# Pair products on one core: another order of tiles, x loaded by single pairs, smaller first loads on two queues, and four products of zeros ahead of the first

## The chip, the core and the metric

The kernel runs on one core of a Trainium2 chip. A core has five engines with an instruction stream each: TensorE (PE in the profile), VectorE (DVE), ScalarE (ACT), GpSimd (POOL) and SyncE (SP), whose stream here only issues loads. They meet through semaphores alone. The metric is the device time of one execution in microseconds, the median of several runs. The span of a profile is the time from the first instruction to the last; the device time of the same execution lies about 1.9 us above it.

## The reference

`x` is 2048 x 40 x 64 in float32 (batch, node, feature) and `param` is 64 x 780 x 64: a 64 x 64 matrix for each of the 780 pairs of nodes i < j. For each batch row and each pair the output is one number, p W q:

```python
p = inputs[:, rowidx]
q = inputs[:, colidx]
out = jnp.einsum('bie,fie,bif->bi', p, param, q)
return out[:, None, :]
```

## The kernel before, in words

**Chunks, tiles and slots.** The batch is cut into 4 chunks of 512. In a chunk the 780 pairs of nodes are cut into 105 tiles, listed in `CHUNK`; `ALL` is this list four times over, 420 tiles. The 40 nodes are ten quads of four nodes (`q`, `m`) and twenty "pairs" of two neighbouring nodes (rows of x on 128 partitions, 64 features each). A `fold` tile (a, m) joins pair a with quad m; it takes two slots, the low and the high half of the features. There are 90 in a chunk. An `own` tile (d, k) holds pairs of nodes inside the eight nodes d; it takes one slot, and there are 15 in a chunk. So a chunk has 195 slots and the program 780.

**One slot.** PE multiplies the weights of the slot (`wT`) with x of a pair (`moving`): two matmuls of 64 rows on the two halves of the array, at the same time, into one of the four positions of PSUM (`ps`, `RING = 4`). Each appears as two matmul records in the profile, so a slot is four records. DVE then multiplies the position with x of the other nodes (`product`, line 235: from `mult` for a fold, from `xo` for an own tile) into `low` or `high`. This frees the position. For a fold POOL adds `high` to `low` (line 257).

**Sums.** After the tiles PE sums over the partitions of each tile's `low` with 0/1 matrices (`pick4`, `pick2`): one step `sums(g)` for each group of `TILES = 4` tiles, eight matmuls, sixteen records. It takes one of the same four PSUM positions, which ACT then copies to `o_blk` and stores. There are 105 such steps. `pe_order` puts the sums of group g at the first end of a tile that is at least `LAG = 10` slots behind the group's last slot. A position p is written when the work in position p - 4 has been read, whether it was a slot or sums (`wait_position_free`). So the row of slots on PE is cut into runs by the sums, and the order of the tiles alone sets how long each run is.

**Order of tiles.** For each quad q: its own tiles, then its folds with all quads m < q. Two or three own tiles can follow each other, and late in a chunk 18 folds do.

**Loads.** SP issues all loads in the order of first use: `moving` by quads (512 KB), `mult` by quads (512 KB), `xo` by own tiles (512 KB), `wT` by groups of five slots (320 KB). A load waits on SP until its buffer is free, and all later loads wait behind it.

Of the kernel before, what the change touches and what calls it, by code (L numbers as in the profile page):

```python
# [16 lines left out]

P = 128  # L20
N = 40
E = 64
NQ = N // 4
BATCH = 2048
CH = 512
# [1 line left out]
RING = 4  # L27
GROUP = 5
WSLOTS = 6
MOVING = 4  # L30
MULT = 18
LOW = 14
HIGH = 4
TILES = 4
LAG = 10
OWN = 4
OUTS = 4


def chunk_tiles():  # L40

    out = []
    for q in range(NQ):
        out += [("own", q // 2, 1), ("own", q // 2, 2)] if q % 2 else [("own", q // 2, 0)]
        for m in range(q):
            out += [("fold", 2 * q, m), ("fold", 2 * q + 1, m)]
    return out


CHUNK = chunk_tiles()  # L50
# [12 lines left out]
OWN_EDGES = [[(0, (1, 3)), (1, (2, 3))],  # L63
             [(6, (7, 4)), (7, (5, 4))],
             [(2, (0, 3)), (5, (6, 4))]]


def pe_order():
# [33 lines left out]
def build(nc, xv, xm, xd, w, out):  # L102
    with ExitStack() as ctx:  # L103
# [3 lines left out]
        def sem(name):  # L107
            return ctx.enter_context(nc.semaphore(name))

        moving = sb("moving", [P, MOVING, 2, CH])  # L110
        mult = sb("mult", [P, MULT, 2, CH])
        xo = sb("xo", [P, OWN, 2, CH])
        wT = sb("wT", [P, WSLOTS, GROUP * P])
        low = sb("low", [P, LOW, 2, CH])
        high = sb("high", [P, HIGH, 2, CH])
        o_blk = sb("o_blk", [P, OUTS, CH])
        pick4 = sb("pick4", [P, 64])
        pick2 = sb("pick2", [P, 64])

        ps = ctx.enter_context(nc.psum_tensor("ps", [P, RING, 2, CH], F32))  # L120

        const_zero = sem("const_zero")
        const_ready = sem("const_ready")
        moving_ready = [sem(f"moving_ready{i}") for i in range(MOVING)]
        mult_ready = [sem(f"mult_ready{i}") for i in range(MULT)]
        own_ready = [sem(f"own_ready{i}") for i in range(OWN)]
# [5 lines left out]
        sums_out = sem("sums_out")  # L132
        stored = [sem(f"stored{i}") for i in range(OUTS)]

        def quad_no(ch, q):
            return ch * NQ + q

        def mult_no(ch, q):
            return ch * (NQ - 1) + q
# [2 lines left out]
            return ch * (NQ // 2 * 3) + 3 * d + k  # L142

        def moving_of(ch, pair):
            return moving[:, quad_no(ch, pair // 2) % MOVING, pair % 2, :]

        def ps_slot(v):
            return ps[:, SLOT_AT[v] % RING, :, :]
# [6 lines left out]
        @block.tensor  # L155
        def _(pe):
            def wait_position_free(p):
                if p >= RING:
                    what, i = ORDER[p - RING]
                    pe.wait_ge(prod_ready if what == "slot" else sums_out, i + 1)  # L160

            def wait_w(v):
                if v % GROUP == 0:
                    g = v // GROUP
                    pe.wait_ge(w_ready[g % WSLOTS], 16 * (g // WSLOTS + 1))

            def slot(v, x_low, x_high):
                wait_w(v)
                wait_position_free(SLOT_AT[v])
                for u, x_pair in enumerate((x_low, x_high)):  # L170
                    rows = slice(64 * u, 64 * u + 64)
                    mm = pe.matmul(ps_slot(v)[:, u, :], wT[rows, v // GROUP % WSLOTS, v % GROUP * P:v % GROUP * P + P],  # L172
                                   x_pair[rows, :], start=True, stop=True)
                mm.then_inc(t_ready, 1)

            def sums(g):
                first, end = g * TILES, (g + 1) * TILES
                pe.wait_ge(prod_ready, FIRST_SLOT[end])
                pe.wait_ge(fold_ready, FOLDS[end])
                wait_position_free(SUMS_AT[g])  # L180
                for j in range(first, end):
                    s = (j - first) // 2
                    pick = pick4 if NSLOT[j] == 2 else pick2
                    for u in range(2):
                        q = 2 * (j % 2) + u
                        mm = pe.matmul(ps_sums(g)[32 * q:32 * q + 32, :], pick[:, 32 - 4 * s:64 - 4 * s], low[:, j % LOW, u, :],  # L186
                                       start=s == 0, stop=s == TILES // 2 - 1)
                mm.then_inc(sums_done, 1)

            def wait_moving(ch, q):  # L190
                n = quad_no(ch, q)
                pe.wait_ge(moving_ready[n % MOVING], 16 * (n // MOVING + 1))

            pe.wait_ge(const_ready, 6)
            g = 0
            for j, (ch, (kind, a, b)) in enumerate(ALL):
                v = FIRST_SLOT[j]
                if kind == "fold":
                    slot(v, moving_of(ch, a), moving_of(ch, a))
                    slot(v + 1, moving_of(ch, a), moving_of(ch, a))  # L200
                elif b == 0:
                    wait_moving(ch, 2 * a)
                    slot(v, moving_of(ch, 4 * a), moving_of(ch, 4 * a))
                elif b == 1:
                    wait_moving(ch, 2 * a + 1)
                    slot(v, moving_of(ch, 4 * a + 3), moving_of(ch, 4 * a + 3))
                else:
                    slot(v, moving_of(ch, 4 * a + 1), moving_of(ch, 4 * a + 2))
                if g < NGROUPS and SUMS_AT[g] == SLOT_AT[FIRST_SLOT[j + 1] - 1] + 1:
                    sums(g)  # L210
                    g += 1
            while g < NGROUPS:
                sums(g)
                g += 1

        @block.vector
        def _(dve):
            dve.memset(pick4[:, :], 0.0).then_inc(const_zero, 1)  # L218
            dve.memset(pick2[:, :], 0.0).then_inc(const_zero, 1)  # L219
            dve.wait_ge(const_zero, 2)  # L220
            for r in range(4):
                dve.memset(pick4[32 * r:32 * r + 32, 32 + r:33 + r], 1.0).then_inc(const_ready, 1)  # L222
            for t in range(2):
                dve.memset(pick2[64 * t:64 * t + 64, 32 + t:33 + t], 1.0).then_inc(const_ready, 1)  # L224

            def twice(row):
                return row.unsqueeze(1).broadcast_to([P, 2, CH])

            def wait_low_free(j):
                if j >= LOW:  # L230
                    dve.wait_ge(sums_done, (j - LOW) // TILES + 1)

            def product(v, to, by):
                dve.wait_ge(t_ready, v + 1)  # L234
                dve.tensor_tensor(to, ps_slot(v), by, ALU.mult).then_inc(prod_ready, 1)  # L235

            for j, (ch, (kind, a, b)) in enumerate(ALL):
                v, f = FIRST_SLOT[j], FOLDS[j]
                wait_low_free(j)
                if kind == "own":  # L240
                    n = own_no(ch, a, b)
                    dve.wait_ge(own_ready[n % OWN], 16 * (n // OWN + 1))
                    product(v, low[:, j % LOW, :, :], xo[:, n % OWN, :, :])
                else:
                    n = mult_no(ch, b)
                    dve.wait_ge(mult_ready[n % MULT], 16 * (n // MULT + 1))
                    product(v, low[:, j % LOW, :, :], twice(mult[:, n % MULT, 0, :]))
                    if f >= HIGH:
                        dve.wait_ge(fold_ready, f - HIGH + 1)
                    product(v + 1, high[:, f % HIGH, :, :], twice(mult[:, n % MULT, 1, :]))  # L250

# [7 lines left out]

        @block.scalar  # L260
        def _(act):
            for g in range(NGROUPS):
                act.wait_ge(sums_done, g + 1)
                if g >= OUTS:
# [6 lines left out]

        @block.sync
        def _(sp):
            def load_moving(ch, q):
                n = quad_no(ch, q)
                if n >= MOVING:
                    pch, pq = divmod(n - MOVING, NQ)
                    last = ("own", pq // 2, 2) if pq % 2 == 0 else ("fold", 2 * pq + 1, pq - 1)
                    sp.wait_ge(t_ready, FIRST_SLOT[tile_no(pch, last) + 1])
                sp.dma_start(moving[:, n % MOVING, :, :], xv[ch, q]).then_inc(moving_ready[n % MOVING], 16)  # L280

            def load_mult(ch, q):
                n = mult_no(ch, q)
                if n >= MULT:
                    pch, pq = divmod(n - MULT, NQ - 1)
                    end = tile_no(pch, ("fold", 2 * NQ - 1, pq)) + 1
                    sp.wait_ge(prod_ready, FIRST_SLOT[end])
                sp.dma_start(mult[:, n % MULT, :, :], xm[ch, q]).then_inc(mult_ready[n % MULT], 16)  # L288

            def load_own(ch, d, k):  # L290
                n = own_no(ch, d, k)
# [5 lines left out]
            def load_w(g):  # L297
                if g >= WSLOTS:
                    sp.wait_ge(t_ready, GROUP * (g - WSLOTS + 1))
                sp.dma_start(wT[:, g % WSLOTS, :], w[g % NGH]).then_inc(w_ready[g % WSLOTS], 16)  # L300

            for j, (ch, (kind, a, b)) in enumerate(ALL):
                if kind == "own" and b < 2:
                    load_moving(ch, 2 * a + b)
                for v in range(FIRST_SLOT[j], FIRST_SLOT[j + 1]):
                    if v % GROUP == 0:
                        load_w(v // GROUP)
                if kind == "own":
                    load_own(ch, a, b)
                    if b != 1 and 2 * a + b // 2 < NQ - 1:  # L310
                        load_mult(ch, 2 * a + b // 2)


# [44 lines left out]
```

## Time and profile before

| | before |
|---|---|
| device time, 3 runs | 920.11 us (919.71 to 921.31) |
| the profiled execution: device time, span | 919.36 us, 917.5 us |
| PE busy | 899.3 us, 98% |
| DVE busy | 886.5 us, 97% |
| POOL busy | 838.8 us, 91% |
| ACT busy | 64.0 us, 7% |

Times in rows are microseconds from the start of the span. A row of the timeline gives the start, the busy time, the engine, the line, the operation with output and inputs, how many such instructions were merged, and in brackets how long the engine had been idle and what ended that. PEld is the weight load ahead of matmuls. DVE's instructions are pipelined: each is shown 1.21 long, yet they start 1.13 apart, so a pause between two starts is 0.08 longer than the idle time shown.

### The profile page before, as it was taken

What the parts mean: (1) busy time and instruction counts of PE and PEld (TensorE: products, weight loads), DVE (VectorE), ACT (ScalarE), POOL (GpSimd) and SP (SyncE); (2) the same over time, 40 slices, a digit from 0 to 9 for tenths busy, and PEclk for the clock granted to TensorE, in tenths of its full rate; (3) what the DMA queues carried; (4) which work ended last, traced back from release to release, by engine and by line L of the source; (5) the groups of instructions that cost most, each with busy time, mean ns of one, the idle gap of its engine ahead of it and who ended that gap; (6) DMA issues with size and microseconds to landing.
All of it is one profiled execution on the core that took longest, in us unless ns stands there. A gap on an engine that the chain in (4) does not pass through costs nothing.

```text
span 917.5 us, 12452 instructions
## 1 busy us (share of the span) xinstructions
PE 899.3 (98%) x4800; PEld 339.5 (37%) x4800; DVE 886.5 (97%) x788; ACT 64.0 (7%) x106; POOL 838.8 (91%) x364
## 2 busy tenths in 40 slices
PE   6999999999999999999999999999999999999996
PEld 2333333333333333333333333333333333333332
DVE  5999999999999999999999999999999999999995
ACT  0000000000000000000000000000000000000000
POOL 2899999999889999999978999999997999999997
PEclk9999999999999999999999999999999999999998
DMA  9843342437654524424675454342657435424210
GB/s 358 315 160 130 134 158 84 149 126 288 241 194 156 179 81 165 154 94 149 239 260 184 156 178 137 111 161 84 231 189 279 167 129 180 153 92 149 93 49 34
DMA packets 57225, 150.75 MB, mean 164 GB/s; under 512 B 6352, under 2 KB 6352, under 8 KB 57168
## 3 DMA queue, kind: packets, MB, share of 16 engines
q1 hardware_dynamic: 42048, 122.44, 38.6%
q10 hardware_dynamic: 15120, 27.53, 8.1%
q8 instruction: 38, 0.62, 0.3%
q14 instruction: 19, 0.16, 0.0%
HBM read 122.42 MB, written 27.53 MB: 163 GB/s over the span
## 4 chain that ended last, share of the span: by engine, by line
PE 98%; DMA 1%; issue 1%; DVE 0%; SPq 0%; DVEq 0%; ACT 0%
PE ps L172 76%; PE ps L186 22%; DMA moving<-xv 1%; DVE high L235 0%; DVEq L103 0%; ACT o_blk L266 0%; SPq L288 0%; SPq L295 0%; SPq L300 0%; SPq L280 0%; DVEq L234 0%
## 5 line engine op out<-in xcount | busy, mean ns | idle before, releaser
L257 POOL TENSOR_TENSOR low<-low,high 128x1024 f32<-128x1024 f32 x360 | 838.6, 2371 | 72.2 <-DVE high L235 71.9
L172 PE MATMUL ps<-moving,wT 64*128 64x512 f32 x3120 | 705.9, 600 | 8.1 <-DMA wT<-w 5.2
L172 PEld LDWEIGHTS ps<-moving,wT 64*128 64x128 f32 x3120 | 290.1, 187 | 424.1 <-issue 277.7
L235 DVE TENSOR_TENSOR low<-ps,mult 128x1024 f32<-128x1024 f32 x360 | 436.3, 1212 | 9.7 <-PE ps L172 9.5
L235 DVE TENSOR_TENSOR high<-ps,mult 128x1024 f32<-128x1024 f32 x360 | 435.9, 1211 | 0.0
L186 PE MATMUL ps<-low,pick 128*32 128x512 f32 x1680 | 203.1, 600 | 7.0 <-issue 4.1
L266 ACT ACTIVATE o_blk<-ps 128x512 f32<-128x512 f32 x105 | 62.7, 597 | 850.3 <-PE ps L186 850.3
L186 PEld LDWEIGHTS ps<-low,pick 128*32 128x32 f32 x1680 | 49.4, 109 | 149.0 <-DVE low L235 79.7
L235 DVE TENSOR_TENSOR low<-ps,xo 128x1024 f32<-128x1024 f32 x60 | 71.1, 1212 | 10.9 <-PE ps L172 10.9
L266 ACT ACT_TABLE_LOAD x1 | 1.3, 1283 | 0.7 <-PEq L342 0.7
L218 DVE MEMSET pick<- 128x64 f32 x1 | 0.1, 112 | 0.8 <-PEq L342 0.8
L222 DVE MEMSET pick<- 32x1 f32 x4 | 0.2, 59 | 0.2
L342 POOL MEMSET const-float32-0.0<- 128x1 f32 x1 | 0.1, 98 | 0.2 <-issue 0.2
L224 DVE MEMSET pick<- 64x1 f32 x2 | 0.1, 59 | 0.1
L219 DVE MEMSET pick<- 128x64 f32 x1 | 0.1, 112 | 0.0
L342 POOL MEMSET const-bfloat16-1.0<- 128x1 bf16 x1 | 0.1, 102 | 0.0
L342 POOL MEMSET const-uint8-127<- 128x1 uint8 x1 | 0.1, 101 | 0.0
L342 POOL MEMSET const-float32-1.0<- 128x1 f32 x1 | 0.1, 98 | 0.0
## 6 DMA issues: line engine op xcount, KB each, us to landing
wT<-w SPq DMA_DIRECT2D x156, 320.0 KB, 3.0
xo<-xd SPq DMA_DIRECT2D x60, 512.0 KB, 6.2
out<-o_blk ACTq DMA_DIRECT2D x105, 256.0 KB, 2.1
moving<-xv SPq DMA_DIRECT2D x40, 512.0 KB, 4.5
mult<-xm SPq DMA_DIRECT2D x36, 512.0 KB, 7.3
```

The source lines that it names most:

```text
L172: mm = pe.matmul(ps_slot(v)[:, u, :], wT[rows, v // GROUP % WSLOTS, v % GROUP * P:v % GROUP * P + P], x_pair[rows, :], start=True, stop=True)
L186: mm = pe.matmul(ps_sums(g)[32 * q:32 * q + 32, :], pick[:, 32 - 4 * s:64 - 4 * s], low[:, j % LOW, u, :], start=s == 0, stop=s == TILES / ...
L218: dve.memset(pick4[:, :], 0.0).then_inc(const_zero, 1)
L219: dve.memset(pick2[:, :], 0.0).then_inc(const_zero, 1)
L222: dve.memset(pick4[32 * r:32 * r + 32, 32 + r:33 + r], 1.0).then_inc(const_ready, 1)
L224: dve.memset(pick2[64 * t:64 * t + 64, 32 + t:33 + t], 1.0).then_inc(const_ready, 1)
L235: dve.tensor_tensor(to, ps_slot(v), by, ALU.mult).then_inc(prod_ready, 1)
L257: pool.tensor_tensor(low[:, j % LOW, :, :], low[:, j % LOW, :, :], high[:, FOLDS[j] % HIGH, :, :], ALU.add).then_inc(fold_ready, 1)
L266: act.activation(o_blk[:, g % OUTS, :], ps_sums(g), ACT.Copy).then_inc(sums_out, 1)
L342: nc = bacc.Bacc("TRN2", target_bir_lowering=False, num_devices=1)
```

## The change

1. **Order of tiles.** The folds of a chunk come first in the old order among themselves, with one own tile after every six folds; the last two own tiles come at the end of the chunk. The weights are laid out in the new order.
2. **x by pairs.** `moving` holds 14 single pairs (256 KB each) in place of 4 quads, loaded in the order of first use. `MULT` falls from 18 to 13, which is room for it.
3. **First loads.** The first pair and the high half of the first `mult` are issued from ACT's queue; SP issues the weights of the first two slots (128 KB), the low half of `mult`, and then the rest of the first weight group.
4. **Products of zeros.** PE starts with `WARM = 4` matmuls of 128 rows and 256 columns on zeros, which wait for one memset only.
5. **Last sums.** The last `sums` waits tile by tile, not for the whole group.

```diff
+WARM = 4
-MOVING = 4
-MULT = 18
+MOVING = 14
+MULT = 13
...
-    out = []
-    for q in range(NQ):
-        out += [("own", q // 2, 1), ("own", q // 2, 2)] if q % 2 else [("own", q // 2, 0)]
-        for m in range(q):
-            out += [("fold", 2 * q, m), ("fold", 2 * q + 1, m)]
-    return out
+    folds = [("fold", 2 * q + a, m) for q in range(1, NQ) for m in range(q) for a in range(2)]
+    own = [("own", d, k) for d in range(NQ // 2) for k in range(3)]
+    out = []
+    for i, tile in enumerate(folds):
+        out.append(tile)
+        if i % 6 == 5 and len(own) > 2:
+            out.append(own.pop(0))
+    return out + own
...
-                pe.wait_ge(prod_ready, FIRST_SLOT[end])
-                pe.wait_ge(fold_ready, FOLDS[end])
                 wait_position_free(SUMS_AT[g])
+                if g < NGROUPS - 1:
+                    pe.wait_ge(prod_ready, FIRST_SLOT[end])
+                    pe.wait_ge(fold_ready, FOLDS[end])
                 for j in range(first, end):
+                    if g == NGROUPS - 1:
+                        pe.wait_ge(prod_ready, FIRST_SLOT[j + 1])
+                        pe.wait_ge(fold_ready, FOLDS[j + 1])
...
+            pe.wait_ge(warm_ready, 1)
+            for _ in range(WARM):
+                pe.matmul(ps[:, RING - 1, 1, 0:256], zeros[:, :], zeros[:, 0:1].broadcast_to([P, 256]),
+                          start=True, stop=True)
...
+            act.dma_start(moving[:, 0, :], xv[0, PAIRS[0]]).then_inc(moving_ready[0], 16)
+            act.dma_start(mult[:, 0, 1, :], xm[0, 0, :, 1, :]).then_inc(mult_ready[0], 16)
...
+            sp.dma_start(wT[:, 0, 0:2 * P], w[0, :, 0:2 * P]).then_inc(w_first, 16)
```

PE at the start of the program, before: slots (line 172, two matmuls each) and sums (line 186, eight).

```order
L172 MATMUL ps<-moving,wT 128x512 x32
L186 MATMUL ps<-low,pick 32x512 x8
L172 MATMUL ps<-moving,wT 128x512 x12
L186 MATMUL ps<-low,pick 32x512 x8
L172 MATMUL ps<-moving,wT 128x512 x12
L186 MATMUL ps<-low,pick 32x512 x8
L172 MATMUL ps<-moving,wT 128x512 x18
```

PE at the same place in the changed kernel: slots have line 196, sums line 214, the products of zeros line 224.

```order
L224 MATMUL ps<-zeros 128x256 x4
L196 MATMUL ps<-moving,wT 128x512 x38
L214 MATMUL ps<-low,pick 32x512 x8
L196 MATMUL ps<-moving,wT 128x512 x12
L214 MATMUL ps<-low,pick 32x512 x8
L196 MATMUL ps<-moving,wT 128x512 x18
L214 MATMUL ps<-low,pick 32x512 x8
L196 MATMUL ps<-moving,wT 128x512 x14
```

The products of zeros stand first, and runs of 16, 6, 6, 9 slots become runs of 19, 6, 9, 7. Over the whole program the runs between sums are, before: 2 of five slots, 31 of six (the last run of all is one), 4 of seven, 54 of eight, 12 of nine, and the first of 16; after: 29 of six, 26 of seven, 22 of eight, 25 of nine, the first of 19, and the last of four.

DVE at the end of the program, before: the last folds, each with a product into `low` and one into `high`.

```order
L235 TENSOR_TENSOR low<-ps,mult 128x1024
L235 TENSOR_TENSOR high<-ps,mult 128x1024
L235 TENSOR_TENSOR low<-ps,mult 128x1024
L235 TENSOR_TENSOR high<-ps,mult 128x1024
L235 TENSOR_TENSOR low<-ps,mult 128x1024
L235 TENSOR_TENSOR high<-ps,mult 128x1024
```

DVE at the end of the changed kernel (line 263 is the same product).

```order
L263 TENSOR_TENSOR low<-ps,mult 128x1024
L263 TENSOR_TENSOR high<-ps,mult 128x1024
L263 TENSOR_TENSOR low<-ps,mult 128x1024
L263 TENSOR_TENSOR high<-ps,mult 128x1024
L263 TENSOR_TENSOR low<-ps,xo 128x1024 x2
```

The last two products now belong to own tiles, which need no addition on POOL; the last product into `high` stands two places earlier.

SP at the start, before:

```order
L280 DMA moving<-xv 128x1024
L300 DMA wT<-w 128x640
L295 DMA xo<-xd 128x1024
L288 DMA mult<-xm 128x1024
L280 DMA moving<-xv 128x1024
```

SP at the start of the changed kernel:

```order
L341 DMA wT<-w 128x256
L325 DMA mult<-xm 128x512
L351 DMA wT<-w 128x384
L316 DMA moving<-xv 128x512 x2
L339 DMA wT<-w 128x640
L316 DMA moving<-xv 128x512
L327 DMA mult<-xm 128x1024
```

What stands ahead of the second tile's slots shrinks from 2368 KB to 1344 KB, with the 512 KB on ACT's queue counted.

## Rows read from the trace of the kernel before

**Rows 1.** The page, busy time of PE.

```profile
PE 899.3 (98%) x4800; PEld 339.5 (37%) x4800; DVE 886.5 (97%) x788; ACT 64.0 (7%) x106; POOL 838.8 (91%) x364
```

**Rows 2.** Busy time by stretch: stretch, length, each engine busy (count), PEclk, DMA share, GB/s.

```profile
14.99:908.17 893.18, 889.01 (x4768) 336.14 (x4764) 882.26 (x777) 62.13 (x104) 835.50 (x359) 1.00 0.47 163
```

**Rows 3.** Timeline of DVE around sums that follow six slots.

```profile
172.76 1.21 DVE L235 TENSOR_TENSOR high<-ps,mult 128x1024 f32<-128x1024 f32 x1
174.26 1.22 DVE L235 TENSOR_TENSOR low<-ps,mult 128x1024 f32<-128x1024 f32 x1 [0.30 <-PE ps L172]
```

**Rows 4.** Chain that ended last, 165 to 191 us: start, length, what.

```profile
165.85 5.35 PE ps L172 x24
171.20 1.85 PE ps L186 x16
173.06 7.07 PE ps L172 x32
...
180.16 1.92 PE ps L186 x16
...
189.21 1.92 PE ps L186 x16
```

**Rows 5.** The same chain: runs of five and of seven slots.

```profile
466.29 4.49 PE ps L172 x20
...
488.87 6.21 PE ps L172 x28
```

**Rows 6.** Timeline of DVE behind a run of five (473.85) and of seven (498.14).

```profile
473.85 1.23 DVE L235 TENSOR_TENSOR low<-ps,mult 128x1024 f32<-128x1024 f32 x1 [0.57 <-PE ps L172]
...
496.89 1.21 DVE L235 TENSOR_TENSOR high<-ps,mult 128x1024 f32<-128x1024 f32 x1
498.14 1.22 DVE L235 TENSOR_TENSOR low<-ps,mult 128x1024 f32<-128x1024 f32 x1
```

**Rows 7.** Timeline of the first 15 us.

```profile
0.82 0.11 DVE L218 MEMSET pick<- 128x64 f32 x1 [0.82 <-PEq L342]
...
5.25 2.08 PE L172 MATMUL ps<-moving,wT 64*128 64x512 f32 x4 [5.25 <-DMA wT<-w]
...
9.85 16.69 PE L172 MATMUL ps<-moving,wT 64*128 64x512 f32 x60 [2.53 <-DMA moving<-xv]
...
13.43 0.34 PEld L172 LDWEIGHTS ps<-moving,wT 64*128 64x128 f32 x2 [0.51 <-issue]
...
14.28 0.19 PEld L172 LDWEIGHTS ps<-moving,wT 64*128 64x128 f32 x2 [0.51 <-issue]
...
14.99 1.23 DVE L235 TENSOR_TENSOR low<-ps,mult 128x1024 f32<-128x1024 f32 x1
```

**Rows 8.** Busy time by stretch, the first 9 us; GB/s is the last column.

```profile
0.00:2.00 2.00, 0.00 (x0) 0.00 (x0) 0.54 (x8) 1.26 (x1) 0.20 (x4) 1.00 0.14 31
2.00:4.00 2.00, 0.00 (x0) 0.00 (x0) 0.00 (x0) 0.02 (x1) 0.00 (x0) 1.00 0.94 329
4.00:7.00 3.00, 1.75 (x4) 0.53 (x4) 0.00 (x0) 0.00 (x0) 0.00 (x0) 1.00 0.99 319
7.00:9.00 2.00, 0.33 (x2) 0.00 (x0) 1.22 (x1) 0.00 (x0) 0.00 (x0) 1.00 1.03 414
```

**Rows 9.** Waits of SP's queue, 20 to 905 us: in total, times, longest.

```profile
SPq L300 <- PE ps L172: 691.5, 143, 6.7
```

**Rows 10.** Timeline of the last 23 us.

```profile
894.93 16.29 POOL L257 TENSOR_TENSOR low<-low,high 128x1024 f32<-128x1024 f32 x7
...
905.33 1.92 PE L186 MATMUL ps<-low,pick 128*32 128x512 f32 x16
...
906.95 1.21 DVE L235 TENSOR_TENSOR high<-ps,mult 128x1024 f32<-128x1024 f32 x1
...
911.32 3.06 PE L186 MATMUL ps<-low,pick 128*32 128x512 f32 x16 [4.07 <-issue]
...
914.43 0.60 ACT L266 ACTIVATE o_blk<-ps 128x512 f32<-128x512 f32 x1 [6.51 <-PE ps L186]
```

More of the change, by code:

```diff
@@ L65, with pairs_of @@
              [(2, (0, 3)), (5, (6, 4))]]
+def pairs_of(tile):
+    kind, a, b = tile
+    return (a, a) if kind == "fold" else [(4 * a, 4 * a), (4 * a + 3, 4 * a + 3), (4 * a + 1, 4 * a + 2)][b]
+PAIRS = list(dict.fromkeys(pair for tile in CHUNK for pair in pairs_of(tile)))
+LAST_TILE = {pair: j for j, tile in enumerate(CHUNK) for pair in pairs_of(tile)}
+NP = len(PAIRS)
 def pe_order():
@@ L108, in sem @@
             return ctx.enter_context(nc.semaphore(name))
-        moving = sb("moving", [P, MOVING, 2, CH])
+        moving = sb("moving", [P, MOVING, CH])
         mult = sb("mult", [P, MULT, 2, CH])
@@ L116, in build @@
         o_blk = sb("o_blk", [P, OUTS, CH])
+        zeros = sb("zeros", [P, P])
         pick4 = sb("pick4", [P, 64])
@@ L120, in build @@
         ps = ctx.enter_context(nc.psum_tensor("ps", [P, RING, 2, CH], F32))
+        warm_ready = sem("warm_ready")
         const_zero = sem("const_zero")
         const_ready = sem("const_ready")
+        w_first = sem("w_first")
+        mult_first = sem("mult_first")
         moving_ready = [sem(f"moving_ready{i}") for i in range(MOVING)]
@@ L133, in build, with pair_no @@
         stored = [sem(f"stored{i}") for i in range(OUTS)]
-        def quad_no(ch, q):
-            return ch * NQ + q
+        def pair_no(ch, pair):
+            return ch * NP + PAIRS.index(pair)
         def mult_no(ch, q):
@@ L144, in moving_of @@
         def moving_of(ch, pair):
-            return moving[:, quad_no(ch, pair // 2) % MOVING, pair % 2, :]
+            return moving[:, pair_no(ch, pair) % MOVING, :]
         def ps_slot(v):
@@ L162, in wait_w, with slot @@
             def wait_w(v):
-                if v % GROUP == 0:
+                if v == 0:
+                    pe.wait_ge(w_first, 16)
+                elif v == 2:
+                    pe.wait_ge(w_ready[0], 16)
+                elif v % GROUP == 0:
                     g = v // GROUP
                     pe.wait_ge(w_ready[g % WSLOTS], 16 * (g // WSLOTS + 1))
-            def slot(v, x_low, x_high):
+            def slot(v, ch, pairs):
                 wait_w(v)
                 wait_position_free(SLOT_AT[v])
-                for u, x_pair in enumerate((x_low, x_high)):
+                for u in range(2):
                     rows = slice(64 * u, 64 * u + 64)
                     mm = pe.matmul(ps_slot(v)[:, u, :], wT[rows, v // GROUP % WSLOTS, v % GROUP * P:v % GROUP * P + P],
-                                   x_pair[rows, :], start=True, stop=True)
+                                   moving_of(ch, pairs[u])[rows, :], start=True, stop=True)
                 mm.then_inc(t_ready, 1)
@@ L188, in sums, with wait_moving @@
                 mm.then_inc(sums_done, 1)
-            def wait_moving(ch, q):
-                n = quad_no(ch, q)
+            def wait_moving(ch, pair):
+                n = pair_no(ch, pair)
                 pe.wait_ge(moving_ready[n % MOVING], 16 * (n // MOVING + 1))
+            pe.wait_ge(warm_ready, 1)
+            for _ in range(WARM):
+                pe.matmul(ps[:, RING - 1, 1, 0:256], zeros[:, :], zeros[:, 0:1].broadcast_to([P, 256]),
+                          start=True, stop=True)
             pe.wait_ge(const_ready, 6)
             g = 0
[L196 to L208, printed above, removed]
+            seen = set()
+            for j, (ch, tile) in enumerate(ALL):
+                for pair in pairs_of(tile):
+                    if (ch, pair) not in seen:
+                        wait_moving(ch, pair)
+                    seen.add((ch, pair))
+                for v in range(FIRST_SLOT[j], FIRST_SLOT[j + 1]):
+                    slot(v, ch, pairs_of(tile))
                 if g < NGROUPS and SUMS_AT[g] == SLOT_AT[FIRST_SLOT[j + 1] - 1] + 1:
@@ L217, in _ @@
         def _(dve):
+            dve.memset(zeros[:, :], 0.0).then_inc(warm_ready, 1)
             dve.memset(pick4[:, :], 0.0).then_inc(const_zero, 1)
@@ L245, in _ @@
                     n = mult_no(ch, b)
-                    dve.wait_ge(mult_ready[n % MULT], 16 * (n // MULT + 1))
+                    if j == 0:
+                        dve.wait_ge(mult_first, 16)
+                    else:
+                        dve.wait_ge(mult_ready[n % MULT], 16 * (n // MULT + 1))
                     product(v, low[:, j % LOW, :, :], twice(mult[:, n % MULT, 0, :]))
+                    if j == 0:
+                        dve.wait_ge(mult_ready[0], 16)
                     if f >= HIGH:
@@ L273, in _, with load_moving @@
         def _(sp):
-            def load_moving(ch, q):
-                n = quad_no(ch, q)
+            def load_moving(ch, pair):
+                n = pair_no(ch, pair)
+                if n == 0:
+                    return
                 if n >= MOVING:
[L277 to L280, printed above, removed]
+                    pch, i = divmod(n - MOVING, NP)
+                    sp.wait_ge(t_ready, FIRST_SLOT[pch * NT + LAST_TILE[PAIRS[i]] + 1])
+                sp.dma_start(moving[:, n % MOVING, :], xv[ch, pair]).then_inc(moving_ready[n % MOVING], 16)
             def load_mult(ch, q):
@@ L287, in load_mult @@
                     sp.wait_ge(prod_ready, FIRST_SLOT[end])
-                sp.dma_start(mult[:, n % MULT, :, :], xm[ch, q]).then_inc(mult_ready[n % MULT], 16)
+                if n == 0:
+                    sp.dma_start(mult[:, 0, 0, :], xm[ch, q, :, 0, :]).then_inc(mult_first, 16)
+                else:
+                    sp.dma_start(mult[:, n % MULT, :, :], xm[ch, q]).then_inc(mult_ready[n % MULT], 16)
             def load_own(ch, d, k):
@@ L300, in load_w @@
                 sp.dma_start(wT[:, g % WSLOTS, :], w[g % NGH]).then_inc(w_ready[g % WSLOTS], 16)
+            sp.dma_start(wT[:, 0, 0:2 * P], w[0, :, 0:2 * P]).then_inc(w_first, 16)
+            seen = set()
             for j, (ch, (kind, a, b)) in enumerate(ALL):
-                if kind == "own" and b < 2:
-                    load_moving(ch, 2 * a + b)
+                for pair in pairs_of((kind, a, b)):
+                    if (ch, pair) not in seen:
+                        load_moving(ch, pair)
+                    seen.add((ch, pair))
+                if kind == "fold" and a == 2 * b + 2:
+                    load_mult(ch, b)
+                if j == 0:
+                    sp.dma_start(wT[:, 0, 2 * P:], w[0, :, 2 * P:]).then_inc(w_ready[0], 16)
                 for v in range(FIRST_SLOT[j], FIRST_SLOT[j + 1]):
-                    if v % GROUP == 0:
+                    if v > 0 and v % GROUP == 0:
                         load_w(v // GROUP)
@@ L309, in _ @@
                     load_own(ch, a, b)
-                    if b != 1 and 2 * a + b // 2 < NQ - 1:
-                        load_mult(ch, 2 * a + b // 2)
 def kernel(r_inputs, L0_rec_param):
@@ L320 @@
     x_t = x.reshape(CHUNKS, CH, NQ, 4, E).transpose(0, 2, 3, 4, 1)
-    xv_in = np.ascontiguousarray(x_t.reshape(CHUNKS, NQ, 2, P, CH).transpose(0, 1, 3, 2, 4))
+    xv_in = np.ascontiguousarray(x_t.reshape(CHUNKS, N // 2, P, CH))
     halves = x_t.reshape(CHUNKS, NQ, 4, 2, E // 2, CH)[:, :NQ - 1]
```

## Prediction, on record before the result was known

> **What bounds the kernel now.** I read the page first: PE is busy 98% of the span [rows 1]. That could end the search, but busy matmuls are not yet a bound, and DVE stands at 97%. So I asked for the middle of the program alone. From the fourth product to the end of the last, DVE does 777 products in 893.18 us [rows 2]. Where it isn't held up DVE takes 1.131 for a product: 189.21 - 180.16 = 9.05 for eight [rows 4]. 777 x 1.131 is 878.8. So DVE is paused for 14.4 us in the middle; the other 24.3 of the span's 917.5 lie at the two ends. These three sums are all that can be gained.
>
> **Who holds up DVE.** The timeline shows the pause: a product starts at 172.76, the next at 174.26, 1.50 later, released by PE [rows 3]. That is 1.50 - 1.13 = 0.37 to 0.38 lost. The chain around it shows why. A run of six slots takes 5.35 and the sums behind it 1.85, together 7.20, while DVE would need 6 x 1.131 = 6.79 [rows 4]. A run of eight between sums at 180.16 and 189.21 takes 9.05 = 8 x 1.131: here DVE sets the pace and PE waits for a PSUM position [rows 4]. So the kernel stands on an edge: DVE bounds it in runs of eight and more, PE in shorter ones, because the sums (1.85) cost PE time in which DVE gets nothing. The four positions don't carry the lead of a long run over to a short one: the run of six above stood behind a run of eight and still lost all but 0.03 of its 0.41. Prices by the length of a run: five slots, 4.49 + 1.85 = 6.34 against 5.65 [rows 5], and a pause of 0.57 + 0.08 = 0.65 [rows 6]; six, 0.38; seven, 6.21 + 1.85 = 8.06 against 7.92 [rows 5], and 498.14 - 496.89 - 1.13 = 0.12 [rows 6]; eight nothing, and so nine.
>
> **Term 1, the middle.** With these prices the runs of before (the last run of all has no successor and is left out) give 30 x 0.38 + 4 x 0.12 + 2 x 0.65 = 13.2 of the 14.4 measured, so the prices hold. The new order spreads the own tiles, but the rule for the sums then makes runs of six and nine where one would think of seven and eight. After: 29 x 0.38 + 26 x 0.12 = 14.1. The middle gets 0.9 **slower**, not faster. Bounds: sevens between nines may cost nothing (29 x 0.38 = 11.0, a gain of 2.2, if a nine's lead were carried over, which the rows speak against); or a seven behind a six may cost as much per run as 0.20 (16.2, a loss of 3.0). I take +0.9.
>
> The loads don't change this. SP's queue spends 691.5 us of the middle waiting for PE to free weight buffers [rows 9]: it is far ahead, six groups of five slots, about 28 us at 1.13 a slot. `MULT` 13 and `MOVING` 14 take the room to run ahead from about two chunks of `mult` to one and a half; the order of reuse leaves each load over 20 us. I take 0. If a load were late, all of `wT` would stand behind it and PE would stop: that is a rival below. POOL needs 16.29 / 7 = 2.33 for a fold [rows 10], DVE 2.26 for its two products; an own tile after six folds gives it 1.13 free against 6 x 0.07 = 0.4 of arrears, so POOL is covered.
>
> **Term 2, the start.** Before, the fourth product starts at 14.99 [rows 7]; carried back three steps DVE's clock starts at 14.99 - 3.39 = 11.6. Two things made it so late. The second slot waited for its quad of x until 9.85, and from there PE stepped in 0.85 (13.43 to 14.28) where eight slots in 7.07 are sixteen steps of 0.44 [rows 4, 7]: it ran at the lower of its two clocks, 1.2 GHz, until about 14.3, 4.4 after it had begun to run without a gap.
>
> After, first the loads. The bytes moved are 0.06 MB by 2.0, 0.72 by 4.0, 1.68 by 7.0 and 2.50 by 9.0 [rows 8]. Before, slot 0 needed 832 KB (0.85 MB, moved by 4.4) and started at 5.25, slot 1 needed 2368 KB (2.42 MB, by 8.8) and started at 9.85 [rows 7, 8]: a load is usable 0.8 to 1.0 after its bytes. Now slot 0 needs 384 KB (0.39 MB, moved by 3.0): usable at 4.0. The second tile needs 1344 KB (1.38 MB, by 6.1): usable at 7.0. Then the zeros. They start at about 1.1, after one memset [rows 7]. At the lower clock a step of 512 columns is 0.85, one of 256 columns 0.43, and a matmul is two steps: four matmuls, 3.4, end at 4.5 to 4.6. So PE, not the load, sets slot 0 at 4.6. Placing the rise of the clock as far behind the first matmul as before, it comes at 5.5: slot 0 takes 0.85 + 0.43, and as before DVE starts 0.35 later (the run at 173.06 has its first product at 174.26, 1.20 for 0.86 of matmul [rows 3, 4]). First product at 6.2. Slot 2 must then be ready for 8.5, so its data by 7.3; they are there at 7.0. Gain 11.6 - 6.2 = 5.4.
>
> Bounds: clock up at once, first product 5.7, gain 5.9. Zeros that also show their weight loads, 8 x 0.34 [rows 7]: slot 0 at 7.2, first product 8.4, gain 3.2. Zeros that do nothing for the clock: it rises at 9.0, three slots of 1.7 from 4.6, third product at 9.75, gain 4.1.
>
> The Trainium skill ("Trainium Kernel Development and Optimization", Key Constraints) says that DMAs from several issuing queues share the same 16 DMA engines and interleave, so that a second queue saves only issue time. By that, the first pair (256 KB) would finish when SP's queue has moved as much beside it, 512 KB in all, and slot 0's data would be usable at about 4.4, not 4.0. The sum would be the same, since 4.4 is still under 4.6.
>
> **Term 3, the end.** Before, the last product starts at 906.95 and is done at 908.16; POOL's last addition ends at 911.22, 3.06 later; the last sums run from 911.32 to 914.38, 3.06 long where 1.85 to 1.92 is usual, after 4.07 idle [rows 10]. So sums end 6.2 behind the last product. After, the last product into `high` is two products (2.26) earlier, so POOL ends 0.8 behind DVE, not 3.06. What is left of the sums then is six of eight matmuls, whose steps on the two column groups take turns: nearly a full 1.85, and at the full clock, since PE does other sums less than 2 us before. 0.8 + 0.1 + 1.85 = 2.75. Gain 6.2 - 2.75 = 3.5. Bounds: at the lower clock 1.2 less, 2.3; POOL without arrears 0.5 more, 4.0. The copy and the store behind it (917.5 - 914.43 = 3.1) stay.
>
> **Sum.** -5.4 + 0.9 - 3.5 = -8.0 on the profiled execution: 919.36 - 8.0 = 911.4, span 909.5. The median of the runs is 0.75 above that execution: 912.1.
>
> **Rivals.**
> - *The middle gains* (the interleaving does away with the pauses). If a nine's lead were carried through a six, most of the 14.4 would go: PE's own need in the middle, 103 sums of 1.85 and their runs, is then the floor, and some 10 us more come off: 902. For it: PE and DVE needs are within 1% of each other. Against: the six behind an eight lost its 0.38 all the same [rows 3, 4].
> - *The start gives less.* Zeros don't raise the clock or show their loads, or the second tile's pair comes late: gain 2 to 3.5 in place of 5.4, and with the dearer sevens 915.
> - *Slower: the clock stays low.* If four zeros and gaps between them and the first slots keep PE at 1.2 GHz, a slot costs 1.71 against DVE's 1.13, 0.34 lost for each us. It decides from 8.0 / 0.34 = 24 us: a clock that rises only after 28 us makes the kernel slower, at 40 us it is 924. Against: before, it rose at 14.3 despite a gap of 2.5.
> - *Slower: SP's queue blocks.* A `moving` or `mult` load waits for a buffer with `wT` behind it. Each of three chunk borders would have to lose 3 us, 921. Against: the lead of over 20 us.
> - *No effect:* the gains at the ends (8.9) eaten by sevens that cost as much as sixes (26 x 0.26 = 6.8 more): 918.9, just short of no change.
>
> **Chances.** Forecast 0.72; start gives less 0.10; middle gains 0.09; sevens as dear as sixes 0.04; the two slower ones 0.05. The measurement can tell about 0.2%, 1.8 us. Faster 0.92, same 0.04, slower 0.04. The range, 908.3 to 916.0, holds the forecast with the bounds of its terms (best -2.2 - 5.9 - 4.0 hardly come together) and the weaker start.
>
> **What would show it.** DVE's first product near 6.2 and no pause before the first sums. PE's steps down to 0.43 before 6. In the middle some 29 pauses of 0.30 idle and 26 of about 0.05, the stretch from the fourth product to the last 0.9 longer. POOL's last addition within 1 us of DVE's last product, and the last sums at 1.85 to 2. Wrong would be: long waits of PE for `moving` or `wT`, pauses that are missing behind sixes, or a pause behind every seven like that of a six.

## The result, and where the time came from

The changed kernel takes 907.95 us (907.44 to 908.52) against 920.09 in the same comparison, ratio 0.9867 with a 95% interval of 0.9851 to 0.9883: 12.1 us faster. The forecast was 912.1 with a range from 908.3 to 916.0. The sign and the two larger terms held; the time lies just under the range, because the middle of the program became faster where I had said slower.

The profiled execution took 908.52 (span 906.7), so between the two profiled executions the span fell by 10.8. The other 1.3 us of the medians' difference are the places of these two executions in their own groups: the one before lay 0.75 under its median, this one 0.57 over its own.

The middle, from the fourth product of DVE to the end of the last, in the changed kernel: busy time by stretch, columns as in [rows 2].

```profile
10.37:900.63 890.26, 889.74 (x4768) 330.48 (x4764) 882.77 (x778) 61.89 (x104) 838.18 (x360) 1.00 0.48 165
```

890.26 against 893.18 [rows 2]: the middle gained 2.9, and DVE is paused for 890.26 - 878.8 = 11.4 of it, not 14.4.

The start in the timeline of the changed kernel, which answers to [rows 7]:

```profile
0.83 0.17 DVE L245 MEMSET zeros<- 128x128 f32 x1 [0.83 <-PEq L387]
...
1.05 3.78 PE L224 MATMUL ps<-zeros 128*128 128x256 f32 x8 [1.05 <-DVE zeros L245]
...
4.76 15.49 PE L196 MATMUL ps<-moving,wT 64*128 64x512 f32 x58
...
5.78 0.34 PEld L196 LDWEIGHTS ps<-moving,wT 64*128 64x128 f32 x2 [0.51 <-issue]
...
6.63 0.25 PEld L196 LDWEIGHTS ps<-moving,wT 64*128 64x128 f32 x2 [0.51 <-issue]
...
6.97 1.23 DVE L263 TENSOR_TENSOR low<-ps,mult 128x1024 f32<-128x1024 f32 x1 [5.14 <-PE ps L196]
7.13 0.19 PEld L196 LDWEIGHTS ps<-moving,wT 64*128 64x128 f32 x2 [0.24 <-issue]
...
10.37 1.22 DVE L263 TENSOR_TENSOR high<-ps,mult 128x1024 f32<-128x1024 f32 x1
```

The zeros run from 1.05 to 4.8 and slot 0 starts at 4.76. Weight loads are 0.85 apart until 6.63, then 0.50 once and 0.43 from there: the granted clock went from 1.2 to 2.4 GHz at 6.75. From 6.97 DVE has no pause before the first sums. Carried back from the fourth product, DVE's clock starts at 10.37 - 3.39 = 6.98, not 11.6: 4.6 gained.

The end in the timeline of the changed kernel, which answers to [rows 10]:

```profile
898.27 2.77 PE L214 MATMUL ps<-low,pick 128*32 128x512 f32 x20
898.28 2.35 DVE L263 TENSOR_TENSOR low<-ps,xo 128x1024 f32<-128x1024 f32 x2
...
901.36 1.91 PE L214 MATMUL ps<-low,pick 128*32 128x512 f32 x12 [0.32 <-POOL low L290]
...
903.31 0.60 ACT L301 ACTIVATE o_blk<-ps 128x512 f32<-128x512 f32 x1 [2.45 <-PE ps L214]
```

DVE's last product is done at 900.63, POOL's last addition at 901.2, the sums at 903.27: 2.64 behind the last product, not 6.2. That is 3.6 gained. The store behind it took 0.3 more than before. 2.9 + 4.6 + 3.6 - 0.3 = 10.8.

**Where the middle differs.** These are three places of DVE's timeline in the changed kernel: behind a run of seven (70.65), of six that follows a seven (77.85), and of six that follows a nine (95.14).

```profile
69.50 1.22 DVE L263 TENSOR_TENSOR high<-ps,mult 128x1024 f32<-128x1024 f32 x1
70.65 1.23 DVE L263 TENSOR_TENSOR low<-ps,mult 128x1024 f32<-128x1024 f32 x1
...
77.85 1.23 DVE L263 TENSOR_TENSOR low<-ps,mult 128x1024 f32<-128x1024 f32 x1 [0.32 <-PE ps L196]
...
95.14 1.22 DVE L263 TENSOR_TENSOR low<-ps,xo 128x1024 f32<-128x1024 f32 x1 [0.23 <-PE ps L196]
```

The first two starts are 1.15 apart, a pause of 0.02 where a seven cost 0.12 before [rows 6]. The six behind a nine costs 0.23 + 0.08 = 0.31, not 0.38 [rows 3]. The six behind a seven still costs 0.32 + 0.08 = 0.40. So the price fell only where the run before had been long enough for PE to be waiting for a PSUM position. Means over all places of these kinds, from the starts of DVE's products:

| pause behind a run of ..., the run ahead of it | before | after |
|---|---|---|
| six, after eight or more | 0.39 (25) | 0.29 (16) |
| six, after seven | 0.42 (2) | 0.42 (13) |
| seven, after eight or more | 0.12 (3) | 0.03 (26) |
| eight and nine | 0.00 (66) | 0.01 (47) |

Next to this stands a second difference, in the gap between a product that frees a position and the sums that wait for it. Weight loads of the sums in the kernel before and in the changed one:

```profile
180.13 0.19 PEld L186 LDWEIGHTS ps<-low,pick 128*32 128x32 f32 x8 [0.83 <-DVE low L235]
...
182.01 0.30 PEld L172 LDWEIGHTS ps<-moving,wT 64*128 64x128 f32 x4 [0.84 <-DVE high L235]
```

```profile
41.19 1.22 DVE L263 TENSOR_TENSOR low<-ps,mult 128x1024 f32<-128x1024 f32 x1
...
42.45 0.16 PEld L214 LDWEIGHTS ps<-low,pick 128*32 128x32 f32 x8 [0.83 <-DVE low L263]
...
44.31 0.30 PEld L196 LDWEIGHTS ps<-moving,wT 64*128 64x128 f32 x4 [0.84 <-DVE high L263]
```

Before, the product ends at 180.01 and the sums start 0.115 later; the next slot follows 1.884 behind. After, the product ends at 42.40, the sums start 0.053 later and the next slot 1.854 behind. All 67 sums of before that start as soon as a product frees their position have the first numbers; in the changed kernel 48 start so, and they have the second (medians): 0.09 saved in each. (Another 20 of its sums start 0.20 behind the product; they follow 0.95 behind PE's weight load before them, so there PE's own work sets the start.) What stood in the diff for it is its fifth part, which I had read as a matter of the last sums alone: it also put the wait for the position ahead of the two others, in every sums.

The trace shows what this does. A weight load there carries one wait at most; further waits stand on a semaphore instruction of their own ahead of it, 0.051 long, which the views of the profile leave out. In both kernels the first weight load of the sums carries a wait on `prod_ready`, and the semaphore instruction lists `prod_ready, fold_ready` before and `fold_ready, prod_ready` after. The times tell which wait is where. Before, in all 67 sums, the semaphore instruction starts 0.039 after the product's end and takes 0.051, and the weight load starts 0.025 behind it: 0.115. So the wait for the position is on the semaphore instruction, and the weight load stands behind it with a wait long satisfied. After, in all 48, the semaphore instruction has run about 1.07 before the product ends; the weight load itself waits for the position, and starts 0.053 after the product. The first two weight loads of the sums also start 0.033 apart before and 0.007 after, which is nearly all of the other 0.03. In both programs it is the wait written first in the source that ends up on the weight load.

### The profile page after: what moved, and what is told of

Same layout as the page of the kernel before. It is cut to its first block, busy times and chain, and to the rows that moved or that the text cites. A ratio compares the mean times of both kernels' runs of the same rounds, so it can differ in the third digit from the quotient of the medians.

```text
span 906.7 us, 12548 instructions
## 1 busy us (share of the span) xinstructions
PE 901.4 (99%) x4808; PEld 336.3 (37%) x4808; DVE 886.8 (98%) x789; ACT 64.0 (7%) x106; POOL 839.9 (93%) x364
## 4 chain that ended last, share of the span: by engine, by line
PE 96%; POOL 3%; DVE 0%; POOLq 0%; issue 0%; ACT 0%; DVEq 0%
PE ps L196 75%; PE ps L214 21%; POOL low L290 3%; PE ps L224 0%; POOLq L119 0%; DVE low L263 0%; DVE high L263 0%; ACT o_blk L301 0%; DVE zeros L245 0%; DVEq L262 0%
## 5 line engine op out<-in xcount | busy, mean ns | idle before, releaser
L214 PEld LDWEIGHTS ps<-low,pick 128*32 128x32 f32 x1680 | 44.3, 109 | 145.3 <-DVE low L263 71.7
L224 PE MATMUL ps<-zeros 128*128 128x256 f32 x8 | 3.8, 654 | 1.1 <-DVE zeros L245 1.1
L224 PEld LDWEIGHTS ps<-zeros 128*128 128x128 f32 x8 | 2.5, 330 | 1.6 <-DVE zeros L245 1.1
```

The source lines that it names most:

```text
L224: pe.matmul(ps[:, RING - 1, 1, 0:256], zeros[:, :], zeros[:, 0:1].broadcast_to([P, 256]), start=True, stop=True)
```

## The experiments

**Theory A**: the order of the waits saves 0.09 wherever a product releases the sums, and that is the missing 3.8 us. **Rival B**: the new order of tiles does it, since long runs carry a lead.

**e1: the kernel before with the position's wait first.**

```diff
-                pe.wait_ge(prod_ready, FIRST_SLOT[end])
-                pe.wait_ge(fold_ready, FOLDS[end])
                 wait_position_free(SUMS_AT[g])
+                pe.wait_ge(prod_ready, FIRST_SLOT[end])
+                pe.wait_ge(fold_ready, FOLDS[end])
```

> The kernel before, with one edit: in sums the wait for a free PSUM position stands ahead of the waits for prod_ready and fold_ready, so that the first matmul waits in the order fold_ready, prod_ready. Theory A (the order of the waits is what made the middle faster than predicted): sums that a product releases start 0.05 after that product's end instead of 0.115 and last 1.854 instead of 1.884; pauses of DVE behind sixes that follow eights or nines fall from 0.39 to 0.29, behind sevens from 0.12 to 0.03; sum of pauses in the middle 14.3 - 25 x 0.10 - 3 x 0.09 = 11.5, device time 2.8 us below before. Rival B (the long runs of nine carry a lead over the sixes, so the order of tiles did it): no change, pauses 14.3.

918.13 us, ratio 0.9982 (0.9973 to 0.9991). The middle by stretch in e1:

```profile
15.09:905.79 890.70, 889.26 (x4768) 330.06 (x4764) 882.15 (x777) 62.09 (x104) 834.91 (x359) 1.00 0.47 163
```

The middle fell from 893.18 to 890.70, pauses from 14.3 to 11.8; sixes after eights and nines cost 0.30, the gap is 0.054. The timeline of e1 shows it at the place of [rows 3]:

```profile
173.85 1.23 DVE L235 TENSOR_TENSOR low<-ps,mult 128x1024 f32<-128x1024 f32 x1 [0.21 <-PE ps L172]
```

0.21 idle in place of 0.30. Theory A gets its number in the middle. The device time fell by 1.5, not 2.8: the profile shows 0.4 of the difference at the end, where PE's granted clock fell at 908.7, before the last sums began, and they ended 3.5 and not 3.2 behind POOL; the start was 0.1 later. The rest is between executions.

**e2: the changed kernel with the position's wait last.**

```diff
-                wait_position_free(SUMS_AT[g])
                 if g < NGROUPS - 1:
                     pe.wait_ge(prod_ready, FIRST_SLOT[end])
                     pe.wait_ge(fold_ready, FOLDS[end])
+                wait_position_free(SUMS_AT[g])
```

> The changed kernel, with the waits of sums in their old order (prod_ready and fold_ready first, the position last; the last sums still wait tile by tile). Theory A: the 68 sums that a product releases start 0.06 later and last 0.03 longer; DVE's pauses in the middle go from 11.4 back to 14.1 to 15.2, device time 3 to 4 us above the changed kernel. Rival B (order of tiles): no change.

911.59 us, ratio 0.9913 (0.99 to 0.9927), 3.6 above the changed kernel. The middle by stretch in e2:

```profile
9.76:903.61 893.85, 890.79 (x4770) 334.92 (x4766) 884.11 (x778) 61.79 (x104) 838.38 (x360) 1.00 0.49 165
```

893.85 against 890.26: 3.6, and pauses of 15.0. That is 0.7 more than the 14.3 of the kernel before, where the prediction's prices gave 0.9 more (14.1 against 13.2). With the waits as they were, the prediction's term 1 comes close. Of the sums 48 start with a product, not the 68 of my expectation, 0.116 after it.

**e5: the changed kernel with the old order of tiles** (`chunk_tiles` as before; the special first load goes by the number of the load instead of the tile).

> The changed kernel with the tile order of before (own tiles of a quad ahead of its folds) and all else of the change. Theory A (in the middle the order of tiles is worth next to nothing; it acts at the two ends): pauses of DVE in the middle about 11.8, as in the kernel before with the position's wait first, against 11.4. Start: the first three products need 512 KB of xo each, the fourth product waits for 3392 KB and starts at about 12 instead of 10.4. End: POOL's last addition ends 3.1 behind DVE's last product instead of 0.6, so the sums end about 1.5 to 2.3 later. Together 912, some 4 us above the changed kernel. Rival B (the interleaving itself shortens the middle): pauses well above 12, device time 915 or more.

914.67 us, ratio 0.9939 (0.9927 to 0.9952), 6.7 above the changed kernel. The middle by stretch in e5:

```profile
14.85:905.20 890.35, 889.85 (x4776) 330.54 (x4773) 882.27 (x777) 62.09 (x104) 834.69 (x359) 1.00 0.48 163
```

It is 890.35 with pauses of 11.5: the same as with the new order (890.26, 11.4). In the middle the new order is worth 0.1. At the ends it is worth the rest. The middle of e1, with the same order of tiles and of waits, is 0.35 longer; that is one single pause near 44, which is 0.82 in e1 and in the kernel before and 0.41 in e5. Some other edit of the change takes it away; which, no run shows. DVE's first products in e5:

```profile
7.60 1.23 DVE L261 TENSOR_TENSOR low<-ps,xo 128x1024 f32<-128x1024 f32 x1 [5.77 <-DMA xo<-xd]
10.47 1.23 DVE L261 TENSOR_TENSOR low<-ps,xo 128x1024 f32<-128x1024 f32 x1 [1.65 <-PE ps L194]
13.14 1.23 DVE L261 TENSOR_TENSOR low<-ps,xo 128x1024 f32<-128x1024 f32 x1 [1.44 <-PE ps L194]
14.85 1.23 DVE L261 TENSOR_TENSOR low<-ps,mult 128x1024 f32<-128x1024 f32 x1 [0.48 <-PE ps L194]
```

Each own tile brings 512 KB of `xo` and new pairs for a single product. The fourth product comes at 14.85, as late as in the kernel before (14.99 [rows 7]), and 2.8 later than I expected of e5: PE stood idle between its loads from 5.8 to 8.3 and fell back to 1.2 GHz (granted clock 2.4 GHz from 4.6, 1.2 from 8.0, 2.4 from 14.8), which my sum of bytes did not hold. So in this profile small loads, the second queue and the zeros alone bring next to nothing; they pay with folds in front. The end in e5:

```profile
903.98 1.22 DVE L261 TENSOR_TENSOR high<-ps,mult 128x1024 f32<-128x1024 f32 x1
...
908.50 1.05 PE L212 MATMUL ps<-low,pick 128*32 128x512 f32 x4 [1.25 <-POOL low L288]
```

The sums end 4.35 behind the last product, 1.7 more than in the changed kernel but 1.9 less than in the kernel before: with folds at the end the tile-by-tile wait does pay. 4.5 for the start, 0.1 for the middle and 1.7 for the end are 6.3 of the 6.7.

**e4: no products of zeros** (the loop taken out, its wait left in).

> The changed kernel without the four products of zeros (the memset and the wait for it stay). Theory A (the zeros bring the rise of the clock forward): slot 0 starts at about 4.0, when its loads are there, instead of 4.76; PE steps in 0.85 until about 9.8; the fourth product starts at about 11.0 instead of 10.37, device time 0.6 to 1.0 us more. Rival B (zeros do nothing for the clock): the rise stays near 6.8, the fourth product starts 0.4 to 0.8 earlier.

909.29 us, ratio 0.9888 (0.9874 to 0.9901), 1.3 above. The start in the timeline of e4:

```profile
4.45 9.77 PE L196 MATMUL ps<-moving,wT 64*128 64x512 f32 x30 [4.45 <-DMA moving<-xv]
...
9.70 0.37 PEld L196 LDWEIGHTS ps<-moving,wT 64*128 64x128 f32 x2 [0.48 <-issue]
10.05 1.23 DVE L260 TENSOR_TENSOR low<-ps,mult 128x1024 f32<-128x1024 f32 x1 [0.48 <-PE ps L196]
10.55 0.26 PEld L196 LDWEIGHTS ps<-moving,wT 64*128 64x128 f32 x2 [0.48 <-issue]
11.04 0.21 PEld L196 LDWEIGHTS ps<-moving,wT 64*128 64x128 f32 x2 [0.22 <-issue]
```

Loads are 0.85 apart until 10.55: the clock rises at 10.65, against 6.75 with zeros, and the fourth product comes at 11.25 instead of 10.37. This is theory A's case, 0.9 in the profile, from one profile without zeros; the medians, 1.3 apart, come from four executions each, and these just overlap (908.43 to 910.11 against 907.44 to 908.52). The Trainium skill says the same of the mechanism ("TensorE: Matmul & The Clock Gate", Part 1): the low clock is what PE has by default, and activity releases it. In these rows the clock is up at 6.75 with the zeros ahead and at 10.65 without, so products of zeros count as such activity here.

**e6: the last sums wait for the whole group** (the two waits inside the loop removed, the condition ahead of it too).

> The changed kernel with the last sums waiting for their whole group, as before, instead of tile by tile. Theory: the last sums then start when POOL's last addition is done and need 1.92 for all sixteen records, as twelve of them took 1.91 in the changed kernel: no change (within 0.2 us). Rival: the tile-by-tile wait brought part of the 3.6 us at the end; then 0.5 to 1 us more, above all if PE's clock falls in the longer idle time.

908.6 us, ratio 0.9877 (0.9863 to 0.989). The last sums in e6:

```profile
900.51 1.93 PE L210 MATMUL ps<-low,pick 128*32 128x512 f32 x16 [1.12 <-POOL low L286]
902.49 0.60 ACT L297 ACTIVATE o_blk<-ps 128x512 f32<-128x512 f32 x1 [2.44 <-PE ps L210]
```

They end 2.62 behind the last product, in the changed kernel 2.64: sixteen records in 1.93 where twelve took 1.91. With own tiles at the end the tile-by-tile wait brings nothing more; either of the two edits shortens the end, and the own tiles do all of it. The 0.6 us between the medians I don't hold for a loss: nothing up to the last sums shows it, the last store took 1.0 us longer to land.

**e7: all first loads from SP** (order: pair, first weights, low half and high half of `mult`).

> The changed kernel with all first loads issued from SP, in the order pair, first weights, low half and high half of mult. Theory (bytes and zeros set the start, not the issue): slot 0 still starts at about 4.8, the fourth product within 0.3 us of 10.37, device time within 0.5 us. Rival (the second queue matters): SP issues each load 0.47 us apart and the pair of the second tile is issued 0.9 later, so DVE pauses at the third product for up to 0.9.

908.48 us, ratio 0.9874 (0.9861 to 0.9888). The start in e7:

```profile
4.55 1.99 PE L196 MATMUL ps<-moving,wT 64*128 64x512 f32 x8
...
5.81 1.23 DVE L263 TENSOR_TENSOR low<-ps,mult 128x1024 f32<-128x1024 f32 x1 [3.98 <-PE ps L196]
...
8.28 0.30 PEld L196 LDWEIGHTS ps<-moving,wT 64*128 64x128 f32 x4 [2.57 <-DMA moving<-xv]
...
9.53 1.22 DVE L263 TENSOR_TENSOR low<-ps,mult 128x1024 f32<-128x1024 f32 x1 [1.36 <-PE ps L196]
```

The clock was up by 4.55 in this execution, so the first product came at 5.81. Then the pair of the second tile, issued at 3.05 instead of 2.12, was usable at 8.28, and DVE paused for 1.36. In e6, whose start is that of the changed kernel, that pair was usable at 6.82 and DVE did not pause. The rival was right in mechanism: the second queue is worth about 1 us where the clock rises early. With the late rise of the changed kernel's profile (third product at 9.24) most of it is hidden, and the medians differ by 0.5 only.

**e3 and e8: LAG = 11 and LAG = 7.** If only short runs cost, the rule that places the sums should be turned so that sixes don't arise.

```diff
-LAG = 10
+LAG = 11
```

> The changed kernel with LAG = 11 for 10: 29 runs of six, 26 of seven, 22 of eight, 25 of nine become 50 of seven, 48 of eight and four shorter ones. Theory A (only runs too short for PE cost, each by its own price): 38 sevens behind longer runs x 0.03, 11 sevens behind sevens x 0.14, a six 0.3, two fives 1.15, so the pauses of the middle fall from 11.4 to about 4.4, device time 7 us less, near 901. Rival B (nines carry a lead over the sixes already, the mean length of a run counts, which is unchanged): no change.

> The changed kernel with LAG = 7: 53 runs of seven, 47 of eight, three of six, none of five. Prices: 37 sevens behind eights x 0.035 = 1.3, 14 sevens behind sevens x 0.14 = 2.0, three sixes x 0.3 = 0.9, together 4.2 against 4.9 measured with LAG = 11 and 11.4 with LAG = 10: device time about 901.5. Rival: with a lag of seven slots POOL's additions are late for the sums and new pauses come in; then above 903.

e3: 902.26 us, ratio 0.9809 (0.9796 to 0.9822). e8: 901.98 us, ratio 0.9802 (0.9789 to 0.9816). The middle by stretch, first in e3:

```profile
10.37:894.10 883.73, 883.43 (x4766) 332.71 (x4764) 881.66 (x778) 61.50 (x103) 837.09 (x360) 1.00 0.49 166
```

and in e8:

```profile
10.10:893.60 883.50, 883.15 (x4770) 332.99 (x4766) 882.10 (x778) 62.09 (x104) 837.01 (x360) 1.00 0.49 167
```

Pauses are 4.9 and 4.6 in place of 11.4, with the same start and the same tiles. My expectations had 4.4 (its terms add up to 4.1) and 4.2. Sevens behind sevens cost 0.146 in e8 (14 of them), sevens behind eights 0.033 (37). No pause comes from POOL. Both versions are faster than both kernels of the change, and equal to each other within what can be told.

**e9: LAG = 7, and in `slot` the position's wait ahead of that for weights.**

```diff
-                wait_w(v)
                 wait_position_free(SLOT_AT[v])
+                wait_w(v)
```

> LAG = 7 as in e8, and in slot the wait for the PSUM position stands ahead of the wait for weights, so that every fifth slot waits in the order w_ready, prod_ready in place of prod_ready, w_ready. Theory (what counts is whether the semaphore that comes last is the last in the instruction's list): those slots start 0.053 after the product that frees their position, not 0.115; where a seven follows a seven the pause stays 0.14, since PE's own work sets it; device time within 0.5 us of e8. Rival (an instruction with several waits is slower whatever their order): still 0.115.

902.18 us, ratio 0.9806 (0.9793 to 0.982). The 49 slots that wait for weights too and start with the product that frees their position start 0.054 after its end; in e8 49 such slots start 0.116 after it. The trace shows the same thing as in the sums. In e8 a semaphore instruction with the wait on `prod_ready` starts 0.039 after the product and the weight load follows behind it; in e9 none stands between the product and the weight load, which waits for `prod_ready` itself. So it is the order, not the number of waits: the gap is 0.05 where the wait that ends last is on the weight load, and 0.12 where it is on the semaphore instruction ahead. In time it brings 0.2 in the middle (883.32 against 883.50), nothing in the medians: in a slot the 0.06 seldom lies on the path.

## Why the prediction was right and wrong, step by step

1. **What bounds the kernel.** Right in the main: the price list by length of run gave 14.1 for the new order and e2 measured 15.0, and it led to e3 and e8. Sixes behind nines cost as much as sixes behind eights (0.31 and 0.30 in e1 and e5), so what a nine has over an eight is not carried over, as the rows had said. The list lacked a small part, the run ahead: behind a seven a seven costs 0.146, behind an eight 0.03 (e8).
2. **Term 1, the middle, "+0.9, slower".** Wrong: -2.9. The step that failed is in the costing of the diff, part 5. I read the moved `wait_position_free` as belonging to the last sums and gave it no price, though it changes all 105. It saves 0.09 at each sums that a product releases, and the pauses fell by that behind 16 sixes and 26 sevens of the new order. With the old waits e2's middle is 893.85, 0.7 above before; with the new ones it is 3.6 lower. My bounds for the middle (-2.2 to +3.0) were drawn from runs alone and did not reach it. The rival "the middle gains" had the sign, by a lead of the nines that the runs don't show. Without this 3.8 the time would have been about 911.8, inside the range.
3. **Term 2, the start, -5.4.** Measured -4.6. The loads were right: the second tile's pair usable at 7.0, 6.82 in e6. The data of slot 0 were usable at 4.45 in e4, where nothing else holds the slot: the prediction's second figure, with the two queues interleaved (4.4), and not its first (4.0). The clock was placed at 5.5; the profile has 6.75, and others with the same zeros 6.75 (e3), 6.4 (e9), 6.2 (e8), 5.5 (e2), 5.0 (e6), 4.6 (e5) and before 4.55 (e7). Against the one profile without them (10.65) the zeros bring the rise forward by 4 to 6 us and leave it uncertain by 2. DVE's first product comes at 6.97 in the changed kernel's profile and at 6.12 in that of e6, whose start is the same code: the 6.2 of the prediction is one of several outcomes.
4. **Term 3, the end, -3.5.** Measured -3.6; its cause is the own tiles at the end, not the new wait (e6). The store behind it cost 0.3 that I had left out.
5. **The loads in the middle, 0.** Right: no wait of PE for `moving` or `wT` appears there. The 0.4 near 44 (e1 against e5) is the one gain of the middle that neither the order of waits nor that of tiles explains.
6. **Median.** I added 0.75 because the profiled execution lay that far under its median. The new one lies 0.57 over its own.

Of the 4.15 us between 912.1 and 907.95, 3.8 are the middle, -0.8 the start, 0.1 the end, -0.3 the store and 1.3 the last point.

## What to carry to other kernels

Where two engines need the same time within a few per cent, look not at their shares but at each stretch between two interruptions of the one, and price it for both; here a number in the placement rule (LAG) was worth 6 us, and the order of tiles in the middle nothing. In a diff, price moved waits by the number of instructions that carry them, even if they look like part of something else. Where an instruction has several waits, write the one that will be satisfied last first, as `wait_position_free` in e1 and e9: there it stood on the instruction itself, and the satisfied ones on the semaphore instruction ahead, which had run by then.

## What the runs showed of the hardware

- A weight load of PE carried one wait at most; others stood on a semaphore instruction ahead of it, 0.051 us long. From the end of the releasing product to the weight load it was 0.053 us when the last wait stood on the weight load and 0.115 when it stood on the semaphore instruction (67 sums in e1 against 67 before, 49 slots in e9 against 49 in e8). In the second case the first two weight loads of the sums also started 0.033 apart in place of 0.007, and the sums took 0.03 longer.
- Products of zeros count for PE's clock, yet the rise varied between 4.55 and 6.75 for the same zeros; without them it came at 10.65 (one profile, e4).
- The clock can fall again within the first microseconds: in e5 the full clock was granted from 4.6 to 8.0 and then not until 14.8; PE had been idle from 5.8 to 8.3.
